# Attention cell: queries from the finished node, and row maxima through one transpose

**Profiler page.** How to read it: one execution, slowest core, us unless ns; L and a number is a source line. 1 busy time by engine, 2 the same in 40 slices (tenths; PEclk the granted TensorE clock), 3 DMA queues, 4 the chain that set the end, 5 groups by cost and what they waited for, 6 DMA issues and landing times.

```text
span 1610.8 us, 28689 instructions
## 1 busy us (share of the span) xinstructions
PE 1276.5 (79%) x10896; PEld 881.3 (55%) x10896; DVE 1072.7 (67%) x1757; ACT 748.0 (46%) x1420; POOL 274.1 (17%) x277
## 2 busy tenths in 40 slices
PE   6767786768897799778996899779977898678328
PEld 5434454435684468545763568446754676347217
DVE  2313335497759866896769776986689676966775
ACT  0133353455555454646445555655464544453322
POOL 0000002032101311131103210221113110221260
PEclk9769899889998899989998999989998999799659
DMA  5132001001210112011200121011201110102102
GB/s 201 17 57 28 11 5 37 1 7 45 54 55 4 50 38 70 5 50 34 59 19 10 45 50 57 2 51 38 69 5 50 37 55 18 40 8 66 43 0 69
DMA packets 108358, 62.98 MB, mean 39 GB/s; under 512 B 71168, under 2 KB 90144, under 8 KB 108096
## 3 DMA queue, kind: packets, MB, share of 16 engines
q1 hardware_dynamic: 108224, 61.15, 14.0%
HBM read 54.02 MB, written 6.59 MB: 38 GB/s over the span
## 4 chain that ended last, share of the span: by engine, by line
PE 54%; DVE 20%; ACT 11%; issue 10%; DMA 2%; POOL 1%; SPq 0%; DVEq 0%; ACTq 0%; POOLq 0%
PE strips L802 7%; PE strips L785 7%; PE attn_out L815 6%; PE ps L975 6%; DVE hb L1448 6%; PE ps L963 5%; ACT probs L1066 5%; DVE hb L1443 3%; PE attn_out L822 3%; DVE rowmax_B L1307 3%; PE ps L728 2%; PE ps L646 2%; PE ps L731 2%; DVE work L1417 2%; DMA w_e<-in_w_e 2%
## 5 line engine op out<-in xcount | busy, mean ns | idle before, releaser
L1066 ACT ACTIVATE probs<-strips 128x1024 f32<-128x1024 f32 x256 | 249.8, 1020 | 119.4 <-PE strips L802 119.4
L1307 DVE TENSOR_REDUCE rowmax_B<-strips 128x4 f32<-128x1024 f32 x192 | 225.9, 1218 | 90.5 <-PE strips L785 89.2
L802 PE MATMUL strips<-qs_b,ks_b 32*128 32x256 f32 x1536 | 117.5, 421 | 53.4 <-ACT probs L1066 47.4
L1448 DVE TENSOR_TENSOR_SCAN hb<-da,hb 128x1024 f32<-128x1024 f32 x64 | 157.9, 2467 | 2.2
L785 PE MATMUL strips<-ks_b,qs_b 32*128 32x256 f32 x1536 | 125.0, 444 | 35.1 <-ACT probs L1066 22.3
L1534 DVE SCALAR_TENSOR_TENSOR work<-hb,ps 128x512 f32<-128x512 f32 x128 | 87.0, 684 | 93.9 <-ACT hb L1192 92.8
L1192 ACT ACTIVATE hb<-ps 128x512 f32<-128x512 f32 x128 | 76.5, 597 | 127.9 <-PE ps L975 126.0
L975 PE MATMUL ps<-ze,w_e 128*128 128x256 f32 x512 | 128.5, 388 | 3.9 <-DVE work L1534 2.3
L963 PE MATMUL ps<-w_e,work 128*128 128x128 f32 x1024 | 125.0, 276 | 1.6 <-DVE work L1534 1.6
L963 PEld LDWEIGHTS ps<-w_e,work 128*128 128x128 f32 x1024 | 121.4, 192 | 8.5 <-issue 3.3
L1153 ACT ACTIVATE da<-gate,a_neg 128x255 f32<-128x255 f32 x256 | 107.7, 500 | 32.0 <-DVE hb L1448 27.7
(11 more groups left out here) (260 smaller groups left out, 2214.7 us busy)
## 6 DMA issues: line engine op xcount, KB each, us to landing
w_e<-in_w_e SPq DMA_DIRECT2D x128, 256.0 KB, 3.2
qs_a<-a_scr SPq DMA_DIRECT2D x8, 512.0 KB, 4.6
ks_a<-a_scr SPq DMA_DIRECT2D x8, 512.0 KB, 5.0
pos<-t_scr SPq DMA_DIRECT2D x8, 264.0 KB, 10.8
a_scr<-qkv_a SPq DMA_DIRECT2D x16, 128.0 KB, 3.6
qs_b<-maxrow_B SPq DMA_DIRECT2D x96, 4.0 KB
probs<-in_b_we_t SPq DMA_DIRECT2D x1, 1280.0 KB, 6.9
x_in<-in_x SPq DMA_DIRECT2D x8, 128.0 KB, 2.1
```

The lines of the kernel that those rows point to most:

```text
L802: mm = pe.matmul(o, strip(ks, b, kind, g, j, kc * P, P), strip(qs, b, kind, g, j, 0, L), start=True, stop=True)
L1066: act.activation(probs[:, group % 2, 2 * i:2 * i + 2, :, :].rearrange("p h a b -> p (h a b)"), strips[i][:, :], ACT.Exp).then_inc(s_exp, 1)
L1307: dve.tensor_reduce(out=rowmax[kind][:, b % sides_n, k % 2, 2 * i:2 * i + 2, :], in_=strips[i][:, :].rearrange("p (h q t) -> p h q t", h=2 ...
L1448: dve.tensor_tensor_scan(flat_h, flat_a, flat_h, 0.0, ALU.mult, ALU.add).then_inc(scan_done.of(b), 1)
```

**Starting point.**

| what | value |
|---|---|
| median of 3 runs | 1613.3 us (1610.91 to 1619.73) |
| profiled execution: its time, its span | 1612.63 us, 1610.8 us |
| busy from 280 to 1300 us (1020 us) | TensorE 864.35, VectorE 760.65, ScalarE 544.84, GpSimd 188.87 us |
| granted TensorE clock in that stretch | 0.94 of full speed |
| first copy of a sequence's input (line 1007), first and last start | 68.4 and 1141.4 us |

**Reference program.**

```python
nodes = {-1: inputs}
for c in range(6):
    nsrc = min(c + 1, 5)
    # eq, ek, ev: which matrices We and biases be this node uses
    in_q, in_k, in_v = (c - 1, c - nsrc, c - nsrc + nsrc // 2)
    q = ew[c, 0] * (nodes[in_q] @ We[eq] + be[eq])
    k = ew[c, 1] * (nodes[in_k] @ We[ek] + be[ek])
    v = ew[c, 2] * (nodes[in_v] @ We[ev] + be[ev])
    o = mha(q, k, v, Wq[c], Wk[c], Wv[c], Wo[c])   # softmax attention, 8 heads
    nodes[c] = act_w[c] * o + q
out = layernorm(nodes[5])
# beside it: a second attention (16 heads of width 8) on the same input; then
# a layer with a state-space scan, a feed-forward net and 8 experts (top 2)
```

**Modification.** The queries of every node are one product per half (`wmq`) of the node's finished input. The matrices for the old form (`wqq`, `woq`), two input arrays, ten products of the setup and the products for their bias are gone. The `node` stage moves from the side lane into the cell lane, behind the context. The maxima of four heads and two halves of the rows are transposed as one 128x8 matrix into 8 rows of 128, where two 128x4 matrices went to 4 rows of 256. The table of places is another one.

```diff
@@ -62,11 +62,10 @@
         CELL += [("max", "B", _g), ("top", "B", _g, 0), ("top", "B", _g, 1), ("rows", "B", _g)]
     for _g in (2 * _c, 2 * _c + 1):
         CELL += [("score", "B", _g), ("exp", "B", _g, 0), ("exp", "B", _g, 1)]
-    CELL += [("values", "B", _c, 0), ("values", "B", _c, 1), ("out", "B", _c), ("post_b", _c), ("ctx", _c)]
-CELL += [("node", NODES - 1), ("end_y",), ("end_root",), ("end_apply",), ("end_scale",), ("end_x",)]
+    CELL += [("values", "B", _c, 0), ("values", "B", _c, 1), ("out", "B", _c), ("post_b", _c), ("ctx", _c), ("node", _c)]
+CELL += [("end_y",), ("end_root",), ("end_apply",), ("end_scale",), ("end_x",)]
 SIDE = []
 for _c in range(NODES):
-    SIDE += [("node", _c - 1)] if _c else []
     SIDE += [("k", _c), ("v", _c)]
 RAW = [("xn_bo",), ("aproj",), ("t_rows",), ("a_write",), ("a_stack",), ("v_read",), ("pos",), ("values_a",)]
 for _g in range(A_GROUPS):
@@ -98,57 +97,58 @@
 
 
 START = {
-    "cell": [0, 24250, 48556, 72846, 97127, 121394, 145701, 169946],
-    "side": [1010, 25288, 49508, 73761, 98072, 122281, 146596, 170858],
-    "raw": [66, 24346, 48604, 72942, 97189, 121477, 145724, 170050],
-    "one": [13, 24300, 48573, 72877, 97147, 121436, 145708, 169948],
+    "cell": [0, 24253, 48456, 72687, 96891, 121107, 145335, 169534],
+    "side": [1562, 25743, 50059, 74267, 98503, 122714, 146936, 171163],
+    "raw": [353, 24589, 48795, 73017, 97219, 121430, 145653, 169858],
+    "one": [76, 24307, 48510, 72728, 96945, 121149, 145366, 169581],
 }
...
@@ -206,9 +206,7 @@
         cols = sb("cols", [P, t["cols"].shape[1]])
         rows = sb("rows", [P, t["rows"].shape[0], D])
         ewb = sb("ewb", [P, 4 * NODES])
-        wq0 = sb("wq0", [P, 2, P])
-        wqq = sb("wqq", [P, NODES - 1, 2, P])
-        woq = sb("woq", [P, NODES - 1, 2, P])
+        wmq = sb("wmq", [P, NODES, 2, P])
         wmk = sb("wmk", [P, NODES, 2, P])
         wmv = sb("wmv", [P, NODES, D])
         wqe = sb("wqe", [P, NODES, D])
@@ -252,7 +250,7 @@
 
         sides = {"B": 2, "A": 1}
         rowmax = {k: sb(f"rowmax_{k}", [P, n, 2, 4, 2]) for k, n in sides.items()}
-        maxrow = {k: [[sb(f"maxrow_{k}{j}{i}", [4, L]) for i in range(2)] for j in range(n)] for k, n in sides.items()}
+        maxrow = {k: [[sb(f"maxrow_{k}{j}{i}", [8, P]) for i in range(2)] for j in range(n)] for k, n in sides.items()}
         probs = sb("probs", [P, 2, 4, 2, L])
         out_sb = sb("out_sb", [P, 2, 512])
         rsum_b = sb("rsum_b", [P, 2, BH])
@@ -519,7 +514,7 @@
 
             first = [(raw_wq, t["b_wq"]), (raw_we_t, t["b_we_t"]), (raw_wk, t["b_wk"]), (raw_wv, t["b_wv"]), (cols[:, :], t["cols"]),
                      (ewb[:, :], t["ew"].partition_broadcast(P)), (raw_wo, t["b_wo"]), (raw_weq, t["b_weq"]), (ident[:, :], t["ident"])]
-            rest = [(raw_weq_t, t["b_weq_t"]), (raw_wo_t, t["b_wo_t"]), (raw_misc, t["a_w12"]),
+            rest = [(raw_misc, t["a_w12"]),
                     (raw_dtt, t["dt_t"]), (raw_dtw, t["dt_w"]), (raw_rel, t["rel_bias"]), (onehot, t["onehot"]),
                     (sel[:, :].bitcast(U16), t["sel"]),
                     (lower[:, :, :], t["lower"].rearrange("a b -> (a b)").partition_broadcast(P)),
@@ -597,7 +592,7 @@
                 sp.wait_ge(*maxrow_done[kind].at(b, k))
                 side, row = (b % 2, BW) if kind == "B" else (0, AW)
                 x = qs["B"][side][:, k % 2, :] if kind == "B" else qs["A"][:, k, :]
-                dst = bass.AP(tensor=x.tensor, offset=x.offset + row * x.ap[0][0], ap=[[STRIP * x.ap[0][0], 4], [1, L]])
+                dst = bass.AP(tensor=x.tensor, offset=x.offset + row * x.ap[0][0], ap=[[STRIP * x.ap[0][0], 4], [P, 2], [1, P]])
                 sp.dma_start(dst, maxrow[kind][side][k % 2][:, :]).then_inc(maxed[kind][k % 2].of(b), 16)
 
             def o_write(b):
@@ -660,19 +655,11 @@
                        (o[:, D + 3:D + 4], raw_wk[:, c, 1, :], col("be", ek), True, True),
                        (o[:, D + 4:D + 5], raw_wv[:, c, :], col("be", ev), True, True)], len(setup_banks))
 
-            pe.wait_ge(s_load, 16 * N_LOADS)
-            for c in range(NODES - 1):
-                pe.wait_ge(s_dve0, 2 * NODES)
-                o = ps[n % 2]
-                setup([(o[:, 0:2 * P], raw_weq_t[:, c, :], wmq[:, c + 1, :, :], True, True),
-                       (o[:, 2 * P:4 * P], raw_wo_t[:, c, :], wmq[:, c + 1, :, :], True, True)])
-
+            pe.wait_ge(s_dve0, 2 * NODES)
             for c in range(NODES):
                 setup([(ps[n % 2][:, 0:1], wob[:, c, :], bias_v[:, c, :], True, True)])
 
-            pe.wait_ge(s_dve0, n)
-            for c in range(NODES - 1):
-                setup([(ps[n % 2][:, g:g + 1], wmq[:, c + 1, g, :], bias_n[:, c, :], True, True) for g in range(2)])
+            pe.wait_ge(s_load, 16 * N_LOADS)
             pe.wait_ge(s_dve0, n + 1)
             n += 1
             pe.matmul(ps[n % 2][:, 0:D], raw_bcol, wob[:, NODES - 1, :], start=True, stop=True).then_inc(s_pe0, 1)
@@ -721,17 +708,10 @@
                     pe.wait_ge(*xn_t_done.at(b))
 
             def queries(b, c):
-                node_input(b, c - 1 if c else 0)
+                node_input(b, c)
                 o = take(b, ("q", c))
-                if c:
-                    for g in range(2):
-                        pe.matmul(o[:, g * L:(g + 1) * L], wqq[:, c - 1, g, :], nt[:, b % 2, c - 1, :], start=(g == 0), stop=False)
-                    pe.wait_ge(*ctx_t_done.at(b, c - 1))
-                    for g in range(2):
-                        mm = pe.matmul(o[:, g * L:(g + 1) * L], woq[:, c - 1, g, :], ctx_bt[:, b % 2, :], start=False, stop=(g == 1))
-                else:
-                    for g in range(2):
-                        mm = pe.matmul(o[:, g * L:(g + 1) * L], wq0[:, g, :], nt[:, b % 2, 0, :], start=True, stop=True)
+                for g in range(2):
+                    mm = pe.matmul(o[:, g * L:(g + 1) * L], wmq[:, c, g, :], nt[:, b % 2, c, :], start=True, stop=True)
                 mm.then_inc(s_ps, 1)
 
             def keys(b, c):
@@ -789,9 +769,7 @@
                 pe.wait_ge(*top_done[kind].at(b, 2 * k + 1))
                 o = take(b, ("rows", kind, k))
                 side = b % 2 if kind == "B" else 0
-                for qc in range(2):
-                    mm = pe.transpose(o[0:4, qc * P:(qc + 1) * P], rowmax[kind][:, side, k % 2, :, qc], ident[:, :])
-                mm.then_inc(s_ps, 1)
+                pe.transpose(o[0:8, 0:P], rowmax[kind][:, side, k % 2, :, :].rearrange("p h q -> p (h q)"), ident[:, :]).then_inc(s_ps, 1)
 
             def score(b, kind, g):
                 pe.wait_ge(*maxed[kind][g % 2].at(b, g // 2))
@@ -1056,7 +1034,7 @@
                     act.wait_ge(*maxed[kind][k % 2].at(b, k // 2 - 1))
                 else:
                     past(act, maxed[kind][k % 2], b - sides_n, n // 2 - 1)
-                act.activation(maxrow[kind][b % sides_n][k % 2][:, :], bank(b, ("rows", kind, k))[0:4, 0:L], ACT.Copy).then_inc(maxrow_done[kind].of(b), 1)
+                act.activation(maxrow[kind][b % sides_n][k % 2][:, :], bank(b, ("rows", kind, k))[0:8, 0:P], ACT.Copy).then_inc(maxrow_done[kind].of(b), 1)
 
             def exp(b, kind, g, i):
                 strips_ready(act, b, "score", kind, g)
@@ -1218,26 +1196,15 @@
                 dve.scalar_tensor_tensor(out=bias_k[:, c, :], in0=o[:, D + 2:D + 4], scalar=ew[1], in1=col("minus").to_broadcast([P, 2]), op0=ALU.mult, op1=ALU.add)
                 dve.tensor_scalar(bias_n[:, c, :], col("be", eq), ew[0], None, ALU.mult)
                 dve.tensor_scalar(bias_v[:, c, :], o[:, D + 4:D + 5], ew[2], None, ALU.mult).then_inc(s_dve0, 1)
-            dve.wait_ge(s_load, 16 * N_LOADS)
             n = 2 * NODES
             k = 2 * NODES
-            for c in range(NODES - 1):
-                dve.wait_ge(s_pe0, k + 1)
-                o = ps[n % 2][:, :].rearrange("p (x g d) -> p x g d", x=2, g=2)
-                dve.tensor_scalar(wqq[:, c, :, :], o[:, 0, :, :], ewb[:, 3 * c:3 * c + 1], None, ALU.mult)
-                dve.tensor_scalar(woq[:, c, :, :], o[:, 1, :, :], ewb[:, 3 * NODES + c:3 * NODES + c + 1], None, ALU.mult).then_inc(s_dve0, 1)
-                n, k = n + 1, k + 1
             for c in range(NODES):
                 dve.wait_ge(s_pe0, k + 1)
                 dve.wait_ge(s_dve0, n)
                 dve.tensor_tensor(bias_n[:, c, :], bias_n[:, c, :], ps[n % 2][:, 0:1], ALU.add).then_inc(s_dve0, 1)
                 n, k = n + 1, k + 1
-            for c in range(NODES - 1):
-                dve.wait_ge(s_pe0, k + 1)
-                dve.wait_ge(s_dve0, n)
-                dve.tensor_tensor(bias_q[:, c + 1, :], bias_q[:, c + 1, :], ps[n % 2][:, 0:2], ALU.add).then_inc(s_dve0, 1)
-                n, k = n + 1, k + 1
-            dve.tensor_copy(wq0[:, :, :], wmq[:, 0, :, :])
+            dve.wait_ge(s_load, 16 * N_LOADS)
+            dve.wait_ge(s_dve0, n)
```

(56 more changed lines are left out.)

**Effect.** Change in run time: -1.6%.

The changed kernel takes 1584.5 us (median of 4 runs, 1582.4 to 1591.9) against 1612.5 us before: a ratio of 0.9836 with a 95% interval of 0.9811 to 0.9862, 26 to 28 us less. The profiled execution took 1582.43 us, its span is 1580.6 us.

A forecast was written before the change was run, and what follows sets the result against it. TensorE was taken as busiest, 79% of the span and 54% of the chain of waits, but not saturated. 1613.3 - 26 (main loop) - 11 (start-up) + 3 (longer chain) gave about 1579 us, between 1556 and 1604.

The forecast's parts named there:

- Start-up: Setup on TensorE: ten products (7.62 us) and later bias products (2.80 us) gone, 11.7 us nearly all on the path; 11 counted.
- Removed work, and its return: Main loop on TensorE: 34.8 us of query products and 14.1 of transposes removed, 54% returned, 26 us off the time.
- Maxima: Main loop on TensorE: one transpose of two lost, 0.11 us each, 128 times, 14.1 us; shorter ScalarE copies given nothing.
- The longer chain of a node: Queries wait for the node's products, ScalarE copy and handover, some 1.4 us per node; mostly hidden, 3 us charged.
- The price of the order: Main loop: the forecast's sum has no separate term for the new order, only 3 us for the longer chain per node.
- The other side: Main loop: longer chain uncovered, 40 nodes at 1.4 us cost 56 us, kernel about 1642 us; chance of slower 0.05.

**Why the prediction was right in sum, with two of its terms wrong against each other.**

The kernel went from 1612.5 to 1584.5 us (ratio 0.9836). The main cause is TensorE work taken off the chain: 40 pairs of query products, 34.8 us. With one such pair per node put back into the changed kernel, it took 1619.8 us, 35 us more.

- **Start-up, right.** The prediction gave 11 us for the ten setup products and their bias products. The first sequence's input was copied at 58.1 us where it was at 68.4, and with that setup put back alone the same copy came at 68.4 again, with an unchanged period between sequences. The shift is 10.3 us and reaches the end in full; that run took 1598.1 us, 13.6 more than the changed kernel, and the rest goes with a lower clock.
- **Removed work, and its return: the step that failed.** The amounts removed, 34.8 us of products and 14.1 us of transposes, were counted rightly from the rows. The share returned was set to TensorE's share of the chain of waits, 54%, so 26 us. For the query products, where 54% would be 19 us, it was much more. With them put back the kernel took 35 us more, of which an estimated 3 go with the clock (0.893 for 0.898). From the old work in the new order (1631.9 us) to the changed kernel with its two transposes put back (1592.1) it was 40 us; less 10 to 14 for the setup, 26 to 30 us are left for the queries, net of their new wait for the node's copy. The share of the chain is an average over the whole span, with setup and tail in it, and says on whom the chain rests, not what happens when a piece that lies on it is removed. The profile before had a sign of it, in its chain by line: the lines of the two pairs, 728 (with the node's input, the pair removed) and 731 (with the context), have 2% each, by the trace 30.7 and 29.5 us, against 34.8 us for 40 pairs. So they lay on it nearly always.

```profile
PE strips L802 7%; PE strips L785 7%; PE attn_out L815 6%; PE ps L975 6%; DVE hb L1448 6%; PE ps L963 5%; ACT probs L1066 5%; DVE hb L1443 3%; PE attn_out L822 3%; DVE rowmax_B L1307 3%; PE ps L728 2%; PE ps L646 2%; PE ps L731 2%; DVE work L1417 2%; DMA w_e<-in_w_e 2%
```

- **Why the share misleads** is seen in TensorE's waits: 337.6 us with the pair back, 340.6 without it. None took up the added work. Those for exponentials and row maxima end at ScalarE and VectorE, which had themselves waited for TensorE's scores (122.7 and 82.7 us in the changed kernel), so a shorter TensorE moves them along and does not lengthen them. The longest, 42.7 us for a VectorE step of the state-space part, is not of this kind, as VectorE sat idle for only 2.2 us before it; why it took up nothing was not tried.
- **Maxima, about right, by another way.** The prediction counted 14.1 us at 54%, 7.6 us. With the two transposes put back, the changed kernel lost 8 to 11 us (some 7 us of noise either way). In the old order the same edit gave nothing (ratio 1.0023), since the granted clock fell from a median of 0.908 to 0.891, and three groups of untouched attention products took 20 us longer: 193 of 1536 records of one group ran wholly at the lower clock level, at a median of 634 ns instead of 379, where it had been 72.
- **The longer chain of a node, about right.** The prediction charged 3 us for it, as most of it is hidden. TensorE's products waited 4.5 us in all for ScalarE's copies of 40 nodes (3.2 of them the query products, in 5 places), and none of the old query products had waited for the context. The copy takes 0.46 us, where the prediction had 0.42.
- **The price of the order: the other term that was wrong.** Apart from that chain the prediction reckoned the order neutral, without a reason. With only the new table of places and the old work the kernel took 1631.9 us against 1610.1: 22 us. At most some 5 of them are due to the queries standing behind the node; with queries and node exchanged in the same table it was still 1627.4. The rest is the table as a whole. It does not make TensorE wait more, it lets it run slower: with the new table the waits fell by 5 us and the busy time rose by 28.0 us, at the lower clock level for 392.8 us instead of 293.9; with the two exchanged the waits were the same (329 us both) and the busy time 14.4 us longer. That a table fitted to shorter stages does not suit the longer ones is a guess, and these 22 us are the price with the old work; what the changed kernel pays of it was not measured.
- **The sum.** Taken singly, the runs say setup -10, query products -35, maxima -8 to -11, order up to +22, together -31 to -34, against -28 measured. Taken one behind the other, from one measured kernel to the next, they say order +22, queries and setup -40, maxima -8, together -26, which is by construction the whole difference to the 1610.1 us of the kernel before in those runs. The two ways differ in the query products (35, or 26 to 30), so that their worth depends on what else is in the kernel. The predicted 1579 us is 5 us off because too small a return (26 where the runs show 34 to 46) and the missing price of the order (up to 22) cancelled. That is luck.
- **The other side.** The feared way, 56 us for the longer chain, did not come: in the changed kernel other products (keys, attention, or an expert's) stand between the node's products and its queries in 36 of 40 places, the wait for the copy is 4.5 us in all, and with the two exchanged only 4.6 us were found.

What stays open is why the clock differs between orders. Within the kernel before, the time follows the granted clock by about 5 us for 0.01 (the line through its 20 runs), and within the one with the single transpose in the old order by about 7.5 (ten runs); the sets of four runs are too small to say. What in an order sets it was not tried. The Trainium skill, page "TensorE: Matmul & The Clock Gate", section "What's actually happening", says that "the default state is throttled, and activity releases the throttle." By that rule work taken away can lower the clock, as the transposes' run shows in the old order (0.908 to 0.891). But the new order alone, with no work taken away, fell to 0.887 as well, and with the query pair put back, which is more work, it was 0.893 and not above the 0.898 of the changed kernel, so that the rule by itself does not order these kernels.

**What to carry to other kernels.**

Take the return of removed work not from the bounding engine's share of the chain, but from the chain share of the removed lines themselves: here a line that stood in it with 30.7 of its 34.8 us was returned with 26 to 35, though the engine is idle a fifth of the time. Price an order that was made anew as a term of its own, with the old work in it, as it can be as large as the gain that it came with. Look too at how much shorter the engine's busy time became than the removed work says: here 41.5 us for 59.3. And read the granted clock of several runs beside the time: a difference of 0.01 was worth about 5 us of 1610 here, more than some edits.

**What the runs showed of the hardware.**

- An edit that removes 14 us of TensorE work and 13 us of ScalarE's can give nothing, because the clock granted to the rest falls: 0.908 to 0.891, and untouched attention products went from 348.6 to 368.7 us.
- The granted clock has two levels in these traces, and a product's time goes by it: successive fp32 products of 256 columns with the keys' matrices start 216 ns apart (median, per record) at the full clock and 427 ns at the lower one.
- The same TensorE instructions in another order, with the same sum of waits, were busy 1290.9 us instead of 1276.5, and in a third order, with 5 us less of waits, 1304.5; the lower clock level held for 338.2, 293.9 and 392.8 us.
- A transpose of 8 columns into 8 rows costs what one of 4 does: 273 ns median record in both kernels, weights loaded in 83 and 84 ns. The second of two started 0.11 us behind the first.
